# A two-way scan stage: second norm in closed form, set-up in another order, four input buffers

### What is the reference?

```python
def _mamba(x, in_w, conv_w, conv_b, xproj_w, dt_w, dt_b, A_log, D, out_w):
    Bn, L, _ = x.shape
    xz = x @ in_w.T
    xi, z = jnp.split(xz, 2, axis=-1)
    xc = lax.conv_general_dilated(xi.transpose(0, 2, 1), conv_w, window_strides=(1,), padding=[(D_CONV - 1, 0)], feature_group_count=D_INNER)
    xc = jax.nn.silu(xc + conv_b[None, :, None]).transpose(0, 2, 1)
    dbl = xc @ xproj_w.T
    dt, Bm, Cm = jnp.split(dbl, [DT_RANK, DT_RANK + D_STATE], axis=-1)
    delta = jax.nn.softplus(dt @ dt_w.T + dt_b)
    A = -jnp.exp(A_log)
    def step(h, inputs):
        d_t, B_t, C_t, u_t = inputs
        dA = jnp.exp(d_t[..., None] * A)
        h = h * dA + (d_t * u_t)[..., None] * B_t[:, None, :]
        y = jnp.einsum('bds,bs->bd', h, C_t)
        return (h, y)
    ...
    y = ys.transpose(1, 0, 2) + xc * D
    y = y * jax.nn.silu(z)
    return y @ out_w.T
```

### What was edited?

The second norm uses the statistics of the first one (`SecondNorm`), and its tiles are made from x directly, ahead of those of the first norm. The convolution of unit (0, 0) is made on VectorE from a plain projection; the other three stay on TensorE. The loads are split in three groups, the matmuls and activations of the set-up stand in another order and use other PSUM pairs, and the joined output weights are made at the end of the set-up. The edge of the decays is cleared (`restart`) ahead of the last softplus for way 0, and between scan and product of step 31 for way 1; the gating of way 0 follows step 32. GpSimd has four input buffers in place of two, and may begin with way 0 once that way's `du` is there. At the end the projection of way 0 runs after the last scan, ahead of the last addition, and half of the next norm's statistics are made in this stage. The decays lie in PSUM pair 0 in both versions. The diff, cut to its core:

```diff
--- before.py
+++ after.py
...
+class SecondNorm:
+
+
+
+
+    def __init__(self, core, ctx, first, steps, rooted):
+        self.core, self.first, self.steps, self.rooted = core, first, steps, rooted
+        self.var = core.tensor(ctx, "mb_var", [P, NT], FP32)
+        self.rstd = core.tensor(ctx, "mb_rstd", [P, NT], FP32)
+        self.root = core.tensor(ctx, "mb_root", [P, NT], FP32)
+
+    def on_scalar(self, act):
+        act.wait_ge(*self.first.steps(self.first.gathered()))
+        act.activation(self.root[:, :], self.first.mv[:, :, 1], ACT.Sqrt, scale=4.0 * (1.0 + self.first.eps),
+                       bias=self.core.eps_squared).then_inc(self.rooted.sem, 1)
+
+    def on_vector(self, dve):
+        steps, var, rstd, root, eps = self.steps, self.var, self.rstd, self.root, self.first.eps
+        dve.wait_ge(*self.first.steps(self.first.gathered()))
+        dve.tensor_scalar(var[:, :], self.first.mv[:, :, 1], -4.0 * (1.0 + eps), -4.0 * eps * eps, ALU.mult, ALU.add)\
+           .then_inc(steps.sem, 1)
+        dve.wait_ge(*self.rooted(1))
...
+        PLAIN, CONV, GATE, XDB, PRE = 1, {(0, 1): 2, (1, 0): 3, (1, 1): 0}, {(0, 0): 3, (0, 1): 0, (1, 0): 1, (1, 1): 2}, \
+            (2, 3), {(0, 0): 1, (0, 1): 2, (1, 0): 0, (1, 1): 3}
+        CONV_ORDER = {(0, 1): 1, (1, 0): 2, (1, 1): 3}
...
+            return hc[:, h, :] if r == 0 else dbu[:, 2 + h, :]
...
+        loads = [(cols[:, :], w["cols"], first_loaded), (in_w[:, 0, :], w["in_w"][:, 0, :], first_loaded),
+                 (taps[0][:, :, :], w["taps0"].partition_broadcast(P), taps_loaded)]
...
+                pool.wait_ge(*first_loaded(32))
+                pool.wait_ge(*taps_loaded(16))
+                pool.tensor_tensor(conv_w[0][:, :, :], taps[0][:, :, :],
+                                   in_w[:, 0, P:2 * P].unsqueeze(1).to_broadcast([P, T, P]),
+                                   ALU.mult).then_inc(sig["weights_scaled"].sem, 1)
+                entry.on_gpsimd(pool)
...
-                pool.wait_ge(*sig["du_ready"](WAYS * HALVES))
-                for n in range(STATES):
-                    r, u = n // N, n % 2
-                    pool.wait_ge(*b_loaded[u](16 * (n // 2) + 16))
-                    for h in range(HALVES):
-                        if n:
-                            pool.wait_ge(*sig["scanned"](2 * n + h - 1))
-                        pool.tensor_tensor(dbu[:, h, :], du[:, r, h, :], b_row[:, u, :], ALU.mult)\
-                            .then_inc(sig["dbu_ready"].sem, 1)
+
+                for k in range(STEPS):
+                    n, h = k // 2, k % 2
+                    pool.wait_ge(*sig["du_ready"](HALVES if k < 2 else WAYS * HALVES))
+                    pool.wait_ge(*b_loaded[n % 2](16 * (n // 2) + 16))
+                    if k >= INPUTS:
+                        pool.wait_ge(*sig["scanned"](k - INPUTS + 1))
+                    pool.tensor_tensor(dbu[:, k % INPUTS, :], du[:, n // N, h, :], b_row[:, n % 2, :], ALU.mult)\
+                        .then_inc(sig["dbu_ready"].sem, 1)
...
-                conv(0)
-                gate(0)
+                plain(PLAIN, 0, 0).then_inc(sig["projected"].sem, 1)
+                pe.wait_ge(*sig["zeroed"](3))
+                conv(0, 1)
+                gate(0, 0)
+                pe.wait_ge(*loaded(ALL))
                 project(0)
+                gate(0, 1)
+                pe.wait_ge(*sig["conv_steps"](T))
                 time_steps(0)
-                conv(1)
+                pe.wait_ge(*sig["sz_ready"](1))
+                conv(1, 0)
+                pe.wait_ge(*sig["sz_ready"](2))
+                conv(1, 1)
                 project(1)
                 time_steps(1)
-                gate(1)
+                for h in range(HALVES):
+                    pe.wait_ge(*sig["delta_ready"](h + 1))
+                    gate(1, h)
...
+                        if k == STEPS - 1:
+                            pe.wait_ge(*sig["scanned"](STEPS))
+                            for t in range(NT):
+                                for g in range(HALVES):
+                                    output(t, 0, g)
...
-                pe.wait_ge(*sig["y_gated"](WAYS * HALVES))
-                for t in range(NT):
-                    for r in range(WAYS):
-                        for h in range(HALVES):
-                            last = pe.matmul(ps[:, 2 + t // 4, t % 4 * P:(t % 4 + 1) * P],
-                                             sz[:, r, h, t * P:(t + 1) * P], join[:, r, h, :],
-                                             start=r == h == 0, stop=r == h == 1)
-                    if t % 4 == 3:
-                        last.then_inc(sig["out_ready"].sem, 1)
+                for h in range(HALVES):
+                    pe.wait_ge(*sig["y_gated"](HALVES + h + 1))
+                    for t in range(NT):
+                        last = output(t, 1, h)
+                        if h and t % 4 == 3:
+                            last.then_inc(sig["out_ready"].sem, 1)
...
+                channels(0, 0)
+                channels(0, 1)
+                gate(0, 0)
+                take_projected(0)
+                act.wait_ge(*loaded(ALL))
+                act.activation(a[:, :, :, :], a[:, :, :, :], ACT.Exp).then_inc(sig["a_exp"].sem, 1)
+                logarithms(0)
+                gate(0, 1)
+                channels(1, 0)
+                channels(1, 1)
+                take_projected(1)
+                act.wait_ge(*sig["a_exp"](1))
+                act.mul(a[:, :, :, :], a[:, :, :, :], -1.0).then_inc(sig["a_ready"].sem, 1)
+                logarithms(1)
+                gate(1, 0)
+                gate(1, 1)
...
-                entry.on_vector(dve)
-                entry.tokens(dve)
+                entry.norm.gather(dve)
                 norm.on_vector(dve)
                 for t in range(NT):
                     norm.normalise(dve, xn[:, t, :], t).then_inc(sig["tile_ready"].sem, 1)
+                entry.norm.invert(dve)
+                entry.normalise(dve)
+                z, out = by_batch(flat(pair(PLAIN))), by_batch(xc[:, 0, 0, :])
+                dve.wait_ge(*first_loaded(32))
+                dve.wait_ge(*sig["projected"](1))
+                dve.tensor_scalar(out, z, tap(T - 1), None, ALU.mult).then_inc(sig["conv_steps"].sem, 1)
+                for j in range(1, T):
+                    dve.wait_ge(*sig["conv_steps"](j))
+                    dve.scalar_tensor_tensor(out[:, :, j:], z[:, :, 0:S - j], tap(T - 1 - j), out[:, :, j:],
+                                             ALU.mult, ALU.add).then_inc(sig["conv_steps"].sem, 1)
+                entry.tokens(dve)
...
-                for r in range(WAYS):
-                    for h in range(HALVES):
-                        soft_steps(r, h)
+                def restart(edge):
+                    dve.memset(by_batch(DA)[:, :, edge:edge + 1], 0.0).then_inc(sig["restart"].sem, 1)
+
+                for h in range(HALVES):
+                    soft_steps(0, h)
+                soft_steps(1, 0)
+                restart(0)
+                soft_steps(1, 1)
...
-                    if k % (2 * N) == 0:
-                        if r == 0:
-                            dve.wait_ge(*sig["sz_ready"](WAYS * HALVES))
-                        else:
-                            dve.wait_ge(*sig["scanned"](k))
-                        edge = 0 if r == 0 else S - 1
-                        dve.memset(DA.rearrange("p (b s) -> p b s", s=S)[:, :, edge:edge + 1], 0.0)\
-                           .then_inc(sig["restart"].sem, 1)
-                        dve.wait_ge(*sig["restart"](r + 1))
...
-                    dve.tensor_tensor_scan(way(HS, r), way(DA, r), way(dbu[:, h, :], r), 0.0, ALU.mult, ALU.add)\
+                    dve.tensor_tensor_scan(way(HS, r), way(DA, r), way(dbu[:, k % INPUTS, :], r), 0.0, ALU.mult, ALU.add)\
                        .then_inc(sig["scanned"].sem, 1)
                     dve.wait_ge(*sig["scanned"](k + 1))
+                    if k == 2 * N - 1:
+                        restart(S - 1)
                     dve.wait_ge(*c_loaded[u](16 * (n // 2) + 16))
                     if k >= 2:
                         dve.wait_ge(*sig["y_added"](k - 1))
                     dve.tensor_tensor(hc[:, h, :], HS, c_row[:, u, :], ALU.mult).then_inc(sig["hc_ready"].sem, 1)
-                    if k % (2 * N) == 2 * N - 1:
-                        dve.wait_ge(*sig["y_added"](k + 1))
+                    if k == 2 * N:
+                        dve.wait_ge(*sig["y_added"](2 * N))
                         for g in range(HALVES):
-                            dve.tensor_tensor(two(sz[:, r, g, :]), pair(2 + g), two(sz[:, r, g, :]), ALU.mult)\
-                               .then_inc(sig["y_gated"].sem, 1)
+                            gate(0, g)
+                for g in range(HALVES):
+                    dve.wait_ge(*sig["y_added"](STEPS - 1 + g))
+                    gate(1, g)
                 dve.wait_ge(*sig["doubled"](1))
```

(112 more changed lines are left out.)

128 lines of the change are left out of this document (54 added, 74 removed).

### Where does the old version spend its time?

How to read it: one execution, slowest core, us unless ns; L and a number is a source line. 1 busy time by engine, 2 the same in 40 slices (tenths; PEclk the granted TensorE clock), 3 DMA queues, 4 the chain that set the end, 5 groups by cost and what they waited for, 6 DMA issues and landing times. The chain is left out here.

```text
span 1465.0 us, 20954 instructions
## 1 busy us (share of the span) xinstructions
PE 1189.1 (81%) x8056; PEld 671.8 (46%) x8075; DVE 909.3 (62%) x1695; ACT 523.1 (36%) x827; POOL 191.6 (13%) x129
## 2 busy tenths in 40 slices
PE   5799996955556555799999954899999798998997
PEld 4345664311112112533567733346666345665564
DVE  3785668188998998555531278675457753554445
ACT  1464222433332332344343332463227543342321
POOL 0100002006665663100000001000000020000000
PEclk9899997979999999799999975899999999999999
DMA  1701111012433442610100002501110100000111
GB/s 57 173 2 32 33 39 65 4 61 100 143 144 117 142 143 72 146 35 2 38 30 30 30 8 58 116 2 33 38 55 1 56 0 2 1 2 8 38 38 31
DMA packets 61620, 77.73 MB, mean 53 GB/s; under 512 B 6657, under 2 KB 50313, under 8 KB 61394
## 3 DMA queue, kind: packets, MB, share of 16 engines
q1 hardware_dynamic: 61522, 76.40, 17.7%
HBM read 66.16 MB, written 10.22 MB: 52 GB/s over the span
## 5 line engine op out<-in xcount | busy, mean ns | idle before, releaser
L2437 PE MATMUL ps<-mb_hc,ident 128*128 128x512 f32 x256 | 128.4, 624 | 108.5 <-DVE mb_hc L2570 108.5
L2357 POOL TENSOR_TENSOR mb_dbu<-mb_du,mb_b_row 128x1024 f32<-128x1024 f32 x64 | 150.5, 2352 | 165.7 <-DVE ps L2564 88.2
L1199 DVE TENSOR_REDUCE sa_mx<-ps 128x4 f32<-128x1024 f32 x96 | 116.5, 1222 | 68.5 <-PE ps L996 67.9
L2564 DVE TENSOR_TENSOR_SCAN ps<-ps,mb_dbu 128x1024 f32<-128x1024 f32 x64 | 147.1, 2298 | 12.7 <-ACT ps L2502 2.6
L1452 DVE TENSOR_TENSOR ff_hid<-ff_gate,ps 128x512 f32<-128x512 f32 x104 | 71.4, 687 | 116.1 <-PE ps L1401 99.7
L1126 ACT ACTIVATE sa_probs<-ps 128x1024 f32<-128x1024 f32 x96 | 98.3, 1024 | 101.9 <-PE ps L1031 101.9
L2437 PEld LDWEIGHTS ps<-mb_hc,ident 128*128 128x128 f32 x256 | 43.7, 190 | 193.2 <-DVE mb_hc L2570 162.3
L2502 ACT ACTIVATE ps<-mb_delta,mb_a 128x1020 f32<-128x1020 f32 x64 | 71.4, 1115 | 168.3 <-DVE ps L2564 159.9
L1439 ACT ACTIVATE ff_gate<-ps 128x512 f32<-128x512 f32 x104 | 62.0, 597 | 194.1 <-PE ps L1397 194.1
L1413 PEld LDWEIGHTS ps<-ff_ring,ff_hid 128*128 128x128 f32 x832 | 100.6, 192 | 23.4 <-issue 23.4
L1397 PE MATMUL ps<-x_feat,ff_ring 128*128 128x512 f32 x208 | 108.8, 605 | 0.0
(11 more groups left out here) (345 smaller groups left out, 1879.1 us busy)
## 6 DMA issues: line engine op xcount, KB each, us to landing
mb_b_row<-L1a_bc SPq DMA_DIRECT2D x32, 512.0 KB, 4.5
mb_c_row<-L1a_bc SPq DMA_DIRECT2D x32, 512.0 KB, 3.8
ne_ring<-in_L1f_mats SPq DMA_DIRECT2D x8, 512.0 KB, 3.5
ff_ring<-in_L0f_units SPq DMA_DIRECT2D x18, 192.0 KB, 2.3
ff_ring<-in_L3f_units SPq DMA_DIRECT2D x18, 192.0 KB, 2.4
ff_ring<-in_L2f_units SPq DMA_DIRECT2D x16, 192.0 KB, 2.4
sa_rows<-L0x_copies SPq DMA_DIRECT2D x12, 192.0 KB, 4.0
sa_rows<-L1x_copies SPq DMA_DIRECT2D x12, 192.0 KB, 4.1
```

The lines of the kernel that those rows point to most:

```text
L1199: dve.tensor_reduce(mx[:, u % 2, 2 * p:2 * p + 2, :].rearrange("p a t -> p (a t)"), ps[:, 2 * p:2 * p + 2, :].rearrange("p a (t k) -> p (a ...
L2357: pool.tensor_tensor(dbu[:, h, :], du[:, r, h, :], b_row[:, u, :], ALU.mult)\
L2437: last = pe.matmul(ps[:, 4 + 2 * h + n, :], core.ident[:, :], hc[:, h, n * HALF:(n + 1) * HALF], start=False, stop=k // 2 % N == N - 1)
L2564: dve.tensor_tensor_scan(way(HS, r), way(DA, r), way(dbu[:, h, :], r), 0.0, ALU.mult, ALU.add)\
```

### What were the times without the change?

| | us |
|---|---|
| time, median of 3 runs | 1464.1 |
| the profiled execution, its own time | 1466.9 |
| its span in the trace | 1465.0 |
| VectorE busy in the span | 909.3 |
| TensorE busy in the span | 1189.1 |
| the 64 scans (VectorE) | 147.1 |
| the 64 products (VectorE) | 78.3 |
| the 64 decays (ScalarE) | 71.4 |
| the 64 inputs (GpSimd) | 150.5 |

### What was expected?

VectorE was taken to bound the scan loop, whose pitch stays. Savings of 19.5 (set-up), 3.4 (turn), 3 (end) and 0.8 us (statistics) sum to 26.7 us, taking 1464.1 to about 1437 us, range 1430 to 1446.

### Did it help?

The edit saved 1.7% of the run time.

The changed kernel takes 1442.78 us in the median (four runs, 1437.52 to 1444.17), against 1464.09 us before. The ratio is 0.9831, with a 95% interval of 0.9812 to 0.985. The profiled execution took 1441.8 us, with a span of 1438.7 us.

A forecast was written before the change was run, and what follows sets the result against it.

The forecast's parts named there:

- Set-up: Stretch before the scan loop: first matmul 8 us earlier, first softplus 17 us earlier, first scan about 19.5 us earlier.
- Turn between the ways: Between the two ways' scans: waits of 2.19 and 1.24 us go, gating of 2.35 us stays on VectorE; saves 3.4 us.
- End: From last product to last addition: way 0's projection moves ahead but also precedes the last addition on TensorE; saves 3 us.
- Statistics: At the stage's end: statistics made early save 0.8 us.
- Buffers: In the scan loop: four input buffers in place of two bring nothing, and the pitch stays.
- GpSimd running ahead disturbs VectorE: Rival in the scan loop: each of 64 steps grows by 0.5 us, adding 32 us, about 1469 us; slower given 0.02.

### Why was the prediction right in its sum, and where it missed?

The main cause of the measured gain is the set-up of the fourth stage: the first scan starts 78.6 us after the stage's first VectorE instruction, where it started after 98.0 us. With the new set-up alone, everything from the first scan on as before, that start stays at 78.7 us and the kernel takes 1447.7 us, 0.9869 of the time before.

- **Set-up, 19.5 us predicted, 19.4 measured.** Its parts: first matmul 8 us earlier, measured 9.1; from there to the first softplus 9 us less, measured 9.7; so softplus 17 us earlier, measured 18.8. A wait ahead of the second way's softplus like that before (5.44 us) was expected; it grew to 7.60 us and took 2.2 us back. That the two misses cancel is luck: the second way's softplus came 16.6 us earlier, and that with the lost wait of 2.60 us ahead of the first scan makes up the gain. Undone alone, the closed form of the second norm is worth 7.4 us at the first scan (about 1.9 us of the later start in that trace are a small product that GpSimd's multiplication lengthened), the half convolution on VectorE 2.7 us, and the order of absolute values and exponentials 1.3 us, from one trace each, the last two perhaps up to 1 us too low. Undone together they are worth 14.4 us, and 5.0 us stay with the rest of the new set-up, which was not tested apart.
- **Part of the early start lay beside GpSimd.** Before, two of the eight small normalising passes lasted 2.37 us each, where the others took 0.33 to 0.42, and each ended within 0.1 us of one of GpSimd's two weight multiplications. After, one lasted 1.41 us, beside a first multiplication that is half as large. So of the 9.1 us at the first matmul 3.2 are the passes (6.38 us in place of 3.21) and 6.0 the shorter chain ahead of them; the prediction had put the whole gain down to the norm's chain. The passes and GpSimd's multiplications, before and then after (start, us, engine, line, operation, tiles, count):

```profile
247.53 6.38 DVE L160 TENSOR_SCALAR mb_xn<-x_tok,mb_mv,mb_rstd 128x128 f32<-128x128 f32 x8
...
247.93 4.70 POOL L2343 TENSOR_TENSOR mb_conv_w<-mb_taps,mb_in_w 128x1024 f32<-128x1024 f32 x2 [6.67 <-DMA mb_fus_b<-in_L1a_fus_b]
```

```profile
245.85 3.21 DVE L2287 TENSOR_SCALAR mb_xn<-x_tok,norm_mv,mb_rstd 128x128 f32<-128x128 f32 x8
...
247.41 1.31 POOL L2418 TENSOR_TENSOR mb_conv_w<-mb_taps,mb_in_w 128x512 f32<-128x512 f32 x1 [2.99 <-DMA mb_taps<-in_L1a_taps]
```

- **Turn between the ways, 3.4 us predicted, 2.1 to 2.2 measured.** This step failed: it took away the waits of 2.19 and 1.24 us around the gating and counted no new one for moving the gating behind the next scan. TensorE may begin way 1's sums only after the gating. It now stood 3.97 us ahead of their first eight passes in place of 2.45, its granted clock in them was 0.68 on the mean, part of it 1.2 GHz, and they took 5.40 us (445.05 to 450.45). With the gating ahead of the next scan they took 3.70 us at a clock of 1.00. So a product two steps later waits 1.41 us for TensorE; with the second norm made as before the eight passes took 6.77 us, and the product waited 2.78 us. An estimate from these rows: with 3.70 us for them and 1.72 for the four that the product waits for, TensorE would be done near 450.5, before VectorE is free at 450.9, so the wait comes with the clock. All five traces with the gating moved have the slow passes and the three others don't; that the longer standing lowers the clock is not shown by a run that changes it alone.
- **End, 3 us predicted, 4.9 measured.** The mechanism was right, its size was too small. Way 0's projection takes 3.84 us on TensorE, 1.2 us of it hidden under the last product; then only the 32 passes of way 1 (3.73 us) are left, some of them beside the last gating, where 64 passes behind it took 9.04 us. About 1.5 us of this is the clock, which the prediction had not weighed: 64 passes took 9.04 us at 0.81 and 3.84 + 3.73 us at 1.00.
- **The stage's sum** came out near the forecast in part by luck, since the turn fell short by 1.2 to 1.3 us, the end brought 1.9 more, and two steps of 4.04 us in the trace before, which no term of the forecast covered, gave 0.7.
- **Statistics, 0.8 us, measured 0.8. Buffers, nothing, measured nothing:** the pitch is 3.69 us with two and with four.
- **GpSimd running ahead disturbs VectorE** was the strongest way to a slower kernel (0.5 us for each step). It didn't happen: the scan took 2298 ns and the product 1225 ns with GpSimd busy for 149 us beside them. The Trainium skill ("SBUF — State Buffer", Who interferes with whom) says that a VectorE instruction with at most one SBUF input, outside the two-port modes, doesn't contend with GpSimd, and one with two does with a GpSimd instruction that reads SBUF. The traces agree: scan and product have one operand in PSUM and kept their times, while a product with both inputs in SBUF, of 8 columns, rose from 0.17 to 2.04 us beside GpSimd's multiplication. The normalising passes, with one SBUF tile as input, lengthened too; in which mode they ran no run here shows.
- **The time, 1437 us predicted, 1442.8 measured, inside the range of 1430 to 1446.** The stage gained slightly more than was forecast (27.2 us, and 0.8 for the statistics, against 26.7), and the spans of the two traces differ by 26.4 us, but the medians only by 21.3. Which stages took the other 5 us no trace shows. Outside the fourth stage the eight traces took from 1108.8 to 1115.2 us; in the trace after the first stage ended 4.4 us later, than in the one before, at a granted clock of 0.71 in place of 0.86, and later stages gave 3.5 us back. The constant that the change adds at the start left the time at 0.999 of the kernel before. The first stage ended anywhere from 36.9 to 41.6 us in eight traces, and the two lowest, 36.9 and 38.5, are those of the two kernels without the rest of the change; whether the change moves this stage is neither shown nor excluded. What sets the clock's course at the start of an execution stays open. The Trainium skill ("TensorE: Matmul & The Clock Gate", What's actually happening) says that the gate's count runs freely and doesn't begin anew with a kernel, so that the point of change depends on where the first matmul falls. The spread of these eight traces is in line with that, but no run here shows it.

### What carries over to other kernels?

Look at the stretch before a long loop as a chain of its own: shortening a loop-bound stage here meant starting its loop earlier, and a closed form for a statistic that was already at hand was the largest of the three parts undone singly. Work that is moved behind a waiting point has users of its own; ask which engine was waiting for its result, when that engine's next consumer comes, and, where it is TensorE, at which clock it goes on. Where a change is worth 1 to 2%, compare the touched stage in both traces as well as the whole time, since untouched stages can move by several microseconds.

### What was not expected of the hardware?

- With the gating behind the next scan TensorE stood 3.97 us in place of 2.45 ahead of eight passes, and these took 5.17 to 6.77 us in five traces, 3.70 us in the three others. With a projection's 64 passes split in two runs it was the other way round: 7.57 us at a clock of 1.00 in place of 9.04 at 0.81.
- An 8-column product on VectorE took 2.04 us in place of 0.17 us beside a GpSimd multiplication that had begun 0.31 us ahead of it, and both ended together (252.08 and 252.07 us).
- The same first stage, with 92 matmuls and 13.0 us of VectorE, took from 36.9 to 41.6 us to its end in eight executions.
- A later start can be paid back in part by the clock: the second way's convolution began 4.1 us later but ran at 1.00 in place of 0.83 of the full clock, and ended 2.7 us later.
